# The second layer's self attention contracts all 32 rows of a head's band

## The diff under test

Both loops of matmuls slice the whole band instead of its first 8 rows (scores) or 11 rows (exponents). Instruction counts, the order, tiles, moved columns and every other engine's work are as before; the rows that are added hold zeros in QT, in KT, or in both.

```diff
 # stage "score", a == 2
                                 g, r = divmod(2 * u + k, 4)
-                                r = slice(32 * r, 32 * r + DH)
+                                r = slice(32 * r, 32 * r + 32)
                                 last = mm(ps[k][:, N * i:N * i + N], QT[r, b, g, 128 * i:128 * i + 128], KT[r, b, g, :],
                                           start=True, stop=True)
...
 # stage "exp", a == 2
                                 g, r = divmod(2 * u + k, 4)
-                                r = slice(32 * r, 32 * r + DH + 3)
+                                r = slice(32 * r, 32 * r + 32)
                                 last = mm(ps[k][:, N * j:N * j + N], KT[r, b, g, 128 * j:128 * j + 128], QT[r, b, g, :],
                                           start=True, stop=True)
```

## The computation

```python
q = fq_sym(x @ Wq)                     # rounded to 8-bit levels, as k and v
scores = jnp.einsum('bhnd,bhmd->bhnm', q, k) * dh ** (-0.5)      # dh = 8
w = jax.nn.softmax(scores, axis=-1)
w = fq_zero(w)                         # rounded to levels of max(w) / 255
out = jnp.einsum('bhnm,bhmd->bhnd', w, v)
```

## Where the time went without the edit

| what | value |
|---|---|
| median of 3 runs | 571.85 us (571.54 to 574.84) |
| the profiled execution, its own time | 568.6 us |
| its span | 566.6 us |
| mean granted TensorE clock | 0.858 |
| busy: TensorE / VectorE / ScalarE / GpSimd | 455.6 / 328.9 / 313.5 / 64.9 us |
| chain that ended last, by engine | TensorE 54%, VectorE 25%, ScalarE 11% |
| matmuls of "exp" in this attention (L832) | 320, 300.9 to 421.0 us |
| matmuls of "score" in this attention (L786) | 160, 274.6 to 340.8 us |

### Profiler output for the unedited kernel

One profiled execution on the slowest core, in us unless ns is written; L12 is line 12 of the kernel. 1 busy time (PEld: TensorE's weight loads), 2 busy tenths in 40 slices (PEclk: granted clock), 3 DMA queues, 4 the chain that ended last, 5 costly groups with the idle time before them and its releaser, 6 DMA issues.

```text
span 566.6 us, 10440 instructions
## 1 busy us (share of the span) xinstructions
PE 455.6 (80%) x3929; PEld 316.9 (56%) x3929; DVE 328.9 (58%) x694; ACT 313.5 (55%) x519; POOL 64.9 (11%) x153
## 2 busy tenths in 40 slices
PE   5665978698899789897557888767988479589997
PEld 2433555556567677886323333333457366468987
DVE  6489637695536263436998651166676691665332
ACT  7810745156674636524206767879994157795221
POOL 8050000000001053022000000000101500000000
PEclk9877989899999999999755857855668699799999
DMA  3677261624030300002000000000000000000000
GB/s 101 120 123 176 71 118 40 119 52 92 11 72 3 92 2 2 2 12 76 1 1 1 1 1 2 1 1 1 2 2 1 1 2 1 1 2 2 13 12 24
DMA packets 16916, 19.22 MB, mean 34 GB/s; under 512 B 2032, under 2 KB 14676, under 8 KB 16868
## 3 DMA queue, kind: packets, MB, share of 16 engines
q1 hardware_dynamic: 16868, 18.56, 15.1%
HBM read 14.45 MB, written 3.85 MB: 32 GB/s over the span
## 4 chain that ended last, share of the span: by engine, by line
PE 54%; DVE 25%; ACT 11%; issue 7%; DMA 1%; POOL 1%; SPq 0%; ACTq 0%; DVEq 0%; POOLq 0%
PE bank L887 8%; DVE mx L1298 6%; ACT E L1068 6%; DVE k_rg L1298 6%; PE bank L943 6%; PE bank L944 6%; PE bank L955 4%; PE bank L832 3%; PE bank L912 3%; PE bank L880 3%; PE bank L841 2%; PE bank L761 2%; PE bank L849 2%; PE bank L800 2%; PE bank L705 2%
## 5 line engine op out<-in xcount | busy, mean ns | idle before, releaser
L1068 ACT ACTIVATE E<-bank,qs 128x1024 f32<-128x1024 f32 (+1 forms) x120 | 110.2, 999 | 18.1 <-PE bank L832 11.4
L1298 DVE TENSOR_REDUCE mx<-bank 128x4 f32<-128x1024 f32 (+1 forms) x60 | 58.7, 1036 | 20.7 <-PE bank L800 20.7
L1298 DVE TENSOR_REDUCE k_rg<-bank 128x4 f32<-128x1024 f32 (+1 forms) x60 | 59.1, 1041 | 15.6 <-PE bank L786 12.5
L471 POOL TENSOR_SCALAR ve<-mv 128x2 f32<-128x2 f32 x24 | 6.5, 269 | 460.6 <-DVE mv L1144 460.4
L1068 ACT ACTIVATE E<-bank 128x1024 f32<-128x1024 f32 (+1 forms) x60 | 49.3, 883 | 11.7 <-PE bank L841 7.3
L1035 ACT COPY Q<-bank 128x768 bf16<-128x768 bf16 x28 | 22.5, 809 | 47.2 <-PE bank L761 47.0
L943 PE MATMUL bank<-hA,F1A 128*128 128x256 f32 x160 | 47.9, 380 | 0.2 <-ACT hB L1008 0.2
L944 PE MATMUL bank<-hB,F1B 96*128 96x256 f32 x160 | 47.7, 378 | 0.0
L1320 DVE TENSOR_SCALAR kx_rg<-E 128x1024 bf16<-128x1024 f32 (+1 forms) x60 | 35.3, 603 | 17.7 <-ACT E L1068 16.1
L832 PE MATMUL bank<-Q 11*128 11x256 bf16 x320 | 33.9, 363 | 8.4 <-ACT E L1068 6.0
L761 PE MATMUL bank<-identb,Q 128*128 128x128 bf16 x280 | 26.4, 261 | 16.9 <-DVE Q L1251 8.7
(11 more groups left out here) (198 smaller groups left out, 895.6 us busy)
## 6 DMA issues: line engine op xcount, KB each, us to landing
Q<-q_parts SPq DMA_DIRECT2D x24, 240.0 KB
q_parts<-k_rg SPq DMA_DIRECT2D x8, 240.0 KB, 5.9
k_rg<-k_parts SPq DMA_DIRECT2D x8, 160.0 KB
k_parts<-k_rg SPq DMA_DIRECT2D x5, 240.0 KB, 2.4
k_rg<-k_parts SPq DMA_DIRECT2D x4, 240.0 KB
k_rg<-k_parts SPq DMA_DIRECT2D x8, 80.0 KB
F1A<-in_L_xattn_ff_w SPq DMA_DIRECT2D x1, 640.0 KB, 5.9
F1A<-in_L_xattn_Wff SPq DMA_DIRECT2D x1, 640.0 KB, 4.4
```

Source lines behind the costliest of these rows:

```text
L1068: A(E[:, i % RING:i % RING + n, :], src, ACT.Exp, scale=SCALE if a < 2 else qs[:, a - 2, 8:9]).then_inc(*done)
L1298: V.tensor_reduce(dst, src, X, ALU.max, negate=True).then_inc(*release(stage, key))
```

## Measured

The edit saved 1.2% of the run time.

The kernel with whole bands takes 563.97 us in the median of 12 runs (562.13 to 566.65), the kernel before 571.89 us beside it (12 runs, 565.30 to 574.84). The ratio is 0.9881, with a 95% interval of 0.9858 to 0.9905: 1.2% faster. The profiled execution took 562.38 us, its span is 560.4 us, and its mean granted clock is 0.893 (before: 566.6 us and 0.858).

What follows compares the result with a forecast made beforehand. Bounds: VectorE before 300 us, TensorE's clock in the first pass above a ScalarE floor, ScalarE in the second. Gains of 7.5, 2.5 and 2 us sum to 12, taken as 10: 571.85 - 10 = 562 us, range 553 to 573.

Steps and rivals of the forecast that it cites:

- The cause: TensorE in scores and exponents: change acts only through its clock, which answers to contracted rows; 562 us, faster by over 1% 0.57.
- its two signs: Before the change, TensorE's clock stayed at 0.50 while busy 3.40 of 3.40 us, and while only 8-row scores ran.
- The sign that held: Before the change, TensorE was busy all of 3.40 us and its clock stayed at 0.50.
- The strongest way to no gain: Clock answers to 32-row bands in use, or added rows aren't enough: stays low, 572 us; within 1% given 0.37.
- Whole bands keep it up for most of the 140 us: Scores and exponents: contracting whole bands holds TensorE's clock up for most of 140 us.
- The first pass: 10 us forecast: 302 to 363 us: 7.5 us from sums, about 2.5 from exponent matmuls; up to 12 could go above ScalarE's floor.
- Nine long groups of float32 sums: First pass, on the chain of waits: 16 matmuls each, 1.94 us at low clock, 1.07 at high; 7.5 us saved.
- the exponent matmuls were to give 2.5 us more: First pass: four exponent matmuls take 0.61 us at the low clock against 0.39; about 2.5 us saved.
- The second pass: ScalarE busy 14.57 of 15 us, so shorter transposes and output projections give back only about 2 us.
- the score stretch: Before 300 us: worth nothing, as VectorE is busy 3.40 of 3.40 us.
- 2 us were taken off the sum by judgement: Whole kernel: some of the 12 us turns into waits for ScalarE and VectorE, so 10 us was taken.

## Afterwards

### Why the prediction was right in its cause and high on its gain

- **The cause holds.** The kernel became faster because its scores and exponents contract 32 rows of a band instead of 8 and 11: TensorE's granted clock is higher with them, and at the same clock nothing of the work is faster (twelve score matmuls take 1.83 us at 0.50 with 8 rows and with 32). In a stretch of 200 exponent matmuls by themselves, 8, 11 and 20 rows stayed at a clock of 0.50 (1.2 GHz) for all of 10.86 us, and 32 rows reached 1.00 (2.4 GHz) and took 8.22 and 7.28 us. In the kernel the mean clock went from 0.858 to 0.893 in the profiled executions and the median from 571.89 to 563.97 us.
- **One of its two signs was no sign.** The prediction took the clock of 0.50 while only 8-row scores ran as evidence that few rows keep it down. TensorE was busy 1.83 of 3.40 us there, and with 32 rows such a stretch still reads 0.50 at the same 1.83 us. The sign that held was the stretch with scores, exponents and sums in which TensorE was busy all of 3.40 us at 0.50: at that place (311.4 us) the clock is 0.95 with 32 rows.
- **Rows, not bands in use.** The strongest way to no gain was that the clock might answer to bands of 32 rows, whatever number of their rows is used. With 20 of the 32 rows the kernel gave a ratio of 0.9936 and a mean clock of 0.871, between the 0.854 of before and the 0.886 of whole bands; so more rows of the same bands count. Whether they count by degrees is open: alone, and in the second pass (the exponents once more, for the weights), 20 rows left the clock as low as 8 and 11 did (0.50 and 0.51), and in the first pass (scores, exponents and their float32 sums) they brought 4.1 of the 5.6 us that whole bands brought. The Trainium skill says in "TensorE: Matmul & The Clock Gate", section "Step-by-step: what each phase is for", that the time of a weight load goes by its columns and not by its rows; the loads of 8, 11 and 20 rows at 0.50, on average 145, 143 and 142 ns, agree.
- **"Whole bands keep it up for most of the 140 us": too much.** That is the step that failed. The clock's mean went from 0.69 to 0.85 in the first pass and from 0.55 to 0.72 in the second, not to 1.00; 308.0 to 311.4 us still ran at 0.50 with TensorE busy throughout.
- **The first pass: 10 us forecast, 5.6 measured.** Nine long groups of float32 sums on the chain of waits were to shrink by 0.85 us each (7.65 us, put down as 7.5), and the exponent matmuls were to give 2.5 us more. Four of the groups are still long (1.65 to 1.86 us), so about five went, 5 x 0.85 = 4.3 us; the shorter exponent matmuls and the waits must make up the rest. That term was mis-sized because the clock rises only part of the way through the pass.
- **The second pass and the score stretch: as forecast, nearly nothing.** The second pass gave about 1 us where 2 were forecast, although its clock rose by 0.17: ScalarE is busy about 46 of its 49 us. Before 300 us VectorE is busy nearly throughout, and nothing came of the clock's short rises there.
- **The total came nearer than its terms.** The terms add up to 12 us and measured 6.6 us. The forecast of 562 us lies within 2 us of the 563.97 us because 2 us were taken off the sum by judgement and the medians differ by 7.9 us, more than the two profiled spans (6.2 us). That is partly luck. The range of 553 to 573 us holds the time of before as well, so to lie inside it says little.
- **What each half carries.** With only the exponents widened the kernel's ratio to the kernel before was 0.9934, with only the scores 0.9924, with both 0.9881, and the intervals overlap. The first pass, from its first exponent matmul to its end, took 64.4 us before, 59.8 us with wide exponents, 58.8 us with wide scores and 58.8 us with both: either raises the clock there, and the gains do not add. In the second pass, which has no scores, only wide exponents raise the clock (0.69 against 0.55), and that is worth 0.9 us.
- **Chance does not explain it.** The interval of the ratio, 0.9858 to 0.9905, leaves out 1. The 25 runs of the kernel before that stood beside the experiments have mean clocks of 0.844 to 0.864, the 12 of the kernel after 0.870 to 0.896, without overlap.

### What to carry to other kernels

Where TensorE is busy and its granted clock still reads 0.50, look at how many rows the matmuls contract: if the operands lie zero-padded in a band anyway, contracting the whole band cost no time here and brought the clock up. Price the gain only over the stretches where TensorE is what the next engine waits for, and don't count on the full clock throughout. Adding work to keep the engine busy was no substitute: 80 extra 128-row matmuls made this kernel 3.5% slower, at a mean clock of 0.841 against 0.854.

### What was unexpected of the hardware

- TensorE can be busy without a gap in the profile and stay at 1.2 GHz: 3.40 of 3.40 us in stretch after stretch of the first pass with the extra full-array matmuls, and 43 us in the stretch that imitates it. The Trainium skill says in "TensorE: Matmul & The Clock Gate", section "What's actually happening", that the clock is set by how busy the engine has lately been. The two levels it gives are those seen here, but by these rows being busy in the profile isn't enough. The ends of matmuls are modelled in the profile, so it could hide pauses of the array; no run tells.
- Lone 128-row matmuls rise to 1.00, and groups of 11-row tiles with sums do, but 11-row tiles with sums and a 128-row matmul ahead of each tile do not. In that mix as in the kernel with the extra matmuls, the 128-row matmul starts 0.33 us ahead of what follows (318.44 to 318.77, at the low clock); among its own kind, at the same clock, 29 of them took 6.0 us (670.8 to 676.8), so 0.21 us each. Why a mix of things that each rise does not rise was not settled.
- Twenty rows by themselves look like eight (0.50 throughout), and so they do in the second pass (0.51), while in the first pass, among scores, sums and transposes, they raise the clock from 0.69 to 0.81. So what rows do to the clock depends on what else runs.
